# New slot tables for the first and last head group of each half, and bank-by-bank copies of the output passes

**Profiler page.** One profiled execution on the slowest core, in us unless ns is written; L12 is line 12 of the kernel. 1 busy time (PEld: TensorE's weight loads), 2 busy tenths in 40 slices (PEclk: granted clock), 3 DMA queues, 4 the chain that ended last, 5 costly groups with the idle time before them and its releaser, 6 DMA issues.

```text
span 3086.5 us, 45067 instructions
## 1 busy us (share of the span) xinstructions
PE 2997.4 (97%) x14352; PEld 2353.0 (76%) x14352; DVE 2120.4 (69%) x2710; ACT 1758.4 (57%) x3728; POOL 750.1 (24%) x575
## 2 busy tenths in 40 slices
PE   8989999999999988989999999999998999999998
PEld 7767777777777767767777777777776888877787
DVE  7657566675667566757566666767666878677877
ACT  5566575757666565575665757575665232233443
POOL 4222231231322245423132312312124000001112
PEclk9999999999999999999999999999998999999999
DMA  3434343433434253434352425334343444456665
GB/s 133 149 117 154 109 154 102 167 122 123 153 109 168 95 175 120 169 106 133 112 172 99 163 92 176 123 123 153 109 147 135 161 143 143 145 188 213 211 215 180
DMA packets 125528, 444.86 MB, mean 144 GB/s; under 512 B 17488, under 2 KB 21712, under 8 KB 109008
## 3 DMA queue, kind: packets, MB, share of 16 engines
q1 hardware_dynamic: 117552, 423.14, 40.4%
q0 software_dynamic: 4096, 14.68, 1.2%
q10 hardware_dynamic: 3744, 5.51, 0.5%
HBM read 397.86 MB, written 45.42 MB: 144 GB/s over the span
## 4 chain that ended last, share of the span: by engine, by line
PE 43%; DVE 4%; issue 3%; DMA 2%; ACT 2%; POOL 1%; SPq 0%; DVEq 0%; POOLq 0%; ACTq 0%
PE bank L1112 7%; PE bank L1114 7%; PE bank L1113 7%; PE bank L1374 5%; PE bank L1376 5%; PE bank L1375 5%; PE bank L1153 4%; DMA acc<-in_w_out 1%; PE bank L1125 1%; DVE units L887 1%; PE bank L1139 1%; DVE x_lo L1368 1%; DVE x_lo L1369 1%; DVE acc L846 0%; ACT x_hi L1360 0%
## 5 line engine op out<-in xcount | busy, mean ns | idle before, releaser
L1112 PE MATMUL bank<-x_hi,w_hi 128*128 128x512 f32 x2576 | 1020.9, 396 | 18.8 <-DVE w_lo L828 9.4
L1114 PE MATMUL bank<-x_hi,w_lo 128*128 128x512 f32 x2576 | 1002.4, 389 | 0.0
L1113 PE MATMUL bank<-x_lo,w_hi 128*128 128x512 f32 x2576 | 1002.1, 389 | 0.0
L846 DVE SCALAR_TENSOR_TENSOR acc<-bank,conv_w,acc 128x511 f32<-128x511 f32 (+2 forms) x576 | 430.3, 747 | 294.1 <-ACT acc L618 267.1
L1112 PEld LDWEIGHTS bank<-x_hi,w_hi 128*128 128x128 f32 x2576 | 484.9, 188 | 135.2 <-issue 21.7
L1114 PEld LDWEIGHTS bank<-x_hi,w_lo 128*128 128x128 f32 x2576 | 484.7, 188 | 102.6
L1113 PEld LDWEIGHTS bank<-x_lo,w_hi 128*128 128x128 f32 x2576 | 485.2, 188 | 94.4
L618 ACT ACTIVATE acc<-bank,tap_par 128x512 f32<-128x512 f32 x192 | 148.6, 774 | 512.0 <-PE bank L1114 346.0
L1374 PE MATMUL bank<-x_hi 128*128 128x512 f32 x1008 | 394.6, 391 | 10.1 <-DVE x_lo L1369 6.9
L1375 PE MATMUL bank<-x_lo,x_hi 128*128 128x512 f32 x1008 | 392.9, 390 | 0.0
L1376 PE MATMUL bank<-x_hi,x_lo 128*128 128x512 f32 x1008 | 392.7, 390 | 0.0
(11 more groups left out here) (164 smaller groups left out, 3337.5 us busy)
## 6 DMA issues: line engine op xcount, KB each, us to landing
units<-cum_scratch SPq DMA_DIRECT2D x128, 1280.0 KB, 6.7
w_raw<-in_w_in SPq DMA_DIRECT2D x160, 512.0 KB, 3.6
xbc<-y_scratch SPq DMA_DIRECT2D x128, 512.0 KB, 3.6
y_scratch<-gate SPq DMA_DIRECT2D x32, 1024.0 KB, 5.7
acc<-in_w_out SPq DMA_DIRECT2D x128, 256.0 KB, 3.8
xbc<-in_x SPq DMA_DIRECT2D x16, 512.0 KB, 5.8
units<-in_x SPq DMA_DIRECT2D x16, 512.0 KB, 3.7
rstd_b<-rc_scratch SPq DMA_DIRECT2D x32, 256.0 KB, 4.6
```

Source lines behind the costliest of these rows:

```text
L846: dve.scalar_tensor_tensor(acc[:, s % 2, back:], bank_proj[s % 2][:, 0:SEQ - back], mix.conv_w[:, at, m, 3 - back:4 - back], acc[:, s % 2, ...
L1112: pe.matmul(out, w_hi[m % 2][:, k, :], hi, start=(k == 0), stop=False)
L1113: pe.matmul(out, w_hi[m % 2][:, k, :], lo, start=False, stop=False)
L1114: mm = pe.matmul(out, w_lo[m % 2][:, k, :], hi, start=False, stop=(k == KT - 1))
```

**Starting point.**

| what | value |
|---|---|
| time, median of 3 | 3085.62 us (3083.61 to 3089.78) |
| the profiled execution: its time, its span | 3087.98 us, 3086.5 us |
| granted TensorE clock, mean over the span | 0.989 |
| TensorE matmuls busy | 2997.4 us (97%) |
| VectorE busy | 2120.4 us (69%) |
| ScalarE busy | 1758.4 us (57%) |
| GpSimd busy | 750.1 us (24%) |
| HBM traffic | 444.86 MB, mean 144 GB/s |

**Task.**

```python
def _layernorm(x, axis=-1, eps=1e-05): ...          # (x - mean) / sqrt(var + eps)

# x is (4, 512, 1024) f32; H=64 heads of P=64, N=128, G=8 groups, K=4
proj = einsum('bld,pd->blp', xn, in_proj_w)
gate, hbc, dt = proj[..., :I], proj[..., I:I + CONV_DIM], proj[..., -H:]
xBC = silu(causal_conv4(hbc, conv_weight) + conv_bias)
x, Bm, Cm = split(xBC)
dt_p = softplus(dt + dt_bias);  dA = exp(dt_p * -exp(A_log))
state = state * dA_t[..., None, None] + (dt_p * x)[..., None] * B_t[:, :, None, :]   # scan over 512
y_t   = einsum('bhpn,bhn->bhp', state, C_t)
y = ys + x * D
var = mean(yg * yg, axis=-1);  yn = yg * rsqrt(var + EPS) * norm_weight   # yg: y in 8 groups of 512
yn = yn * silu(gate)
s = einsum('bli,di->bld', yn, out_proj_w)

# second branch on xn (n=4 streams of 256): logits of x_norm, 50 Sinkhorn iterations on a 4x4 per token,
x_mixed = einsum('btij,btjc->btic', H_res, streams(xn))
f = x_mixed + (einsum('btnc,btn->btc', streams(xn), H_pre) @ W_branch) * H_post
out = x + s * silu(f)
```

**Change tried.**

- FIRST: the decays of units 5 and 7 are loaded one slot earlier, the exponentials of unit 7's first half too, and the score products (`attn`) of units 4 to 7 stand one slot earlier (19, 20, 22, 23 become 18, 19, 21, 22).
- LAST: decay loads of units 0 to 3 and 5, 7 are earlier; exponentials of units 2 to 7 are placed anew, mostly later, and the score product of unit 2 one slot later; `norm` and all that follows it stands one slot later.
- The two squares of a pair stand in two slots instead of one, in all plans.
- In the last group of all, GpSimd issues the y stores itself; SyncE no longer does. TensorE runs that group's remaining slots up to `norm` (the multiplication of its last pair, units 6 and 7) ahead of the first output products. The second pair of output k-tiles is loaded into spare SBUF space with semaphores of its own.
- Front of the second half: VectorE takes the low parts of the transposed x one step earlier, and one layer-norm statistic one step later. Two semaphores of the statistics become one.
- Output passes: the last product of each bank signals, ScalarE copies banks 0 to 3 and VectorE 4 to 7, each as its bank ends, instead of even and odd banks after the whole pass.

The diff, cut:

```diff
...
-    def __init__(self, cb, load, exp, attn, turn, mult, gate_from, norm_after):
+    def __init__(self, cb, load, exp, attn, turn, mult, gate_from):
         self.cb, self.bc = cb, [s + 1 for s in cb]
         self.load, self.exp, self.attn, self.turn, self.mult = load, exp, attn, turn, mult
-        self.square = [s + 1 for s in mult]
+        self.square = [s + 1 + u % SEQS for u, s in enumerate(mult)]
         self.gate = [max(s + 1, gate_from + 1 + u) for u, s in enumerate(mult)]
-        self.norm = [s + norm_after for s in mult[-SEQS:]]
+        self.norm = [s + 3 for s in mult[-SEQS:]]
         self.var = [s + 1 for s in self.norm]
...
-FIRST = Plan(cb=[9, 11], load=[9, 10, 12, 13, 16, 17, 19, 20],
-             exp=[10, 11, 12, 13, 13, 14, 15, 16, 17, 17, 18, 18, 20, 20, 21, 21],
-             attn=[12, 14, 16, 17, 19, 20, 22, 23], turn=[13, 13, 15, 15, 18, 18, 20, 20],
-             mult=[15, 15, 18, 18, 20, 20, 23, 23], gate_from=CONV_SLOTS, norm_after=3)
+FIRST = Plan(cb=[9, 11], load=[9, 10, 12, 13, 16, 16, 19, 19],
+             exp=[10, 11, 12, 13, 13, 14, 15, 16, 17, 17, 18, 18, 20, 20, 20, 21],
+             attn=[12, 14, 16, 17, 18, 19, 21, 22], turn=[13, 13, 15, 15, 18, 18, 20, 20],
+             mult=[15, 15, 18, 18, 20, 20, 23, 23], gate_from=CONV_SLOTS)
 LATER = Plan(cb=[4, 6], load=[5, 6, 9, 10, 13, 14, 17, 18],
              exp=[6, 7, 8, 9, 10, 11, 12, 13, 14, 15, 16, 17, 18, 19, 20, 21],
              attn=[8, 10, 12, 14, 16, 18, 20, 22], turn=[8, 8, 11, 11, 15, 15, 19, 19],
-             mult=[11, 11, 15, 15, 19, 19, 23, 23], gate_from=CONV_SLOTS, norm_after=3)
-LAST = Plan(cb=[4, 6], load=[5, 6, 8, 9, 12, 13, 15, 16],
-            exp=[6, 7, 8, 9, 9, 10, 11, 12, 13, 13, 14, 15, 16, 16, 17, 18],
-            attn=[8, 10, 11, 13, 15, 16, 18, 19], turn=[8, 8, 11, 11, 14, 14, 17, 17],
-            mult=[11, 11, 14, 14, 17, 17, 20, 20], gate_from=CONV_SLOTS, norm_after=2)
+             mult=[11, 11, 15, 15, 19, 19, 23, 23], gate_from=CONV_SLOTS)
+LAST = Plan(cb=[4, 6], load=[4, 5, 6, 7, 12, 12, 15, 15],
+            exp=[6, 7, 8, 9, 10, 11, 12, 12, 14, 14, 15, 15, 17, 17, 18, 18],
+            attn=[8, 10, 12, 13, 15, 16, 18, 19], turn=[8, 8, 11, 11, 14, 14, 17, 17],
+            mult=[11, 11, 14, 14, 17, 17, 20, 20], gate_from=CONV_SLOTS)
 DRAIN = max(LAST.store) + 1
...
 STAGE = [XT, XT + 1, 0, 1, 2, XT, XT + 1, 3]
 LN_STEPS = 4
-STATS_AT = [{t: [0, 1, 2] if t == 0 else [t + 2] for t in range(NT - 2)}, {0: [4], 2: [5], 3: [6], 5: [7]}]
+STATS_AT = [{t: [0, 1, 2] if t == 0 else [t + 2] for t in range(NT - 2)}, {1: [4], 2: [5], 3: [6], 5: [7]}]
 SCALE_AT = [{t: [0, 1] if t == 0 else [t + 1] for t in range(NT - 1)}, {2: [4], 3: [5], 4: [6], 6: [7]}]
...
                 sp.wait_ge(rstd_stored[q], 16 * (g + 1))
                 sp.dma_start(rstd_b[:, q, :], d["rc"][q].partition_broadcast(P)).then_inc(rstd_loaded[q], 16)
-            for q in due(plan.store, s):
+            for q in due([] if ends_all(half, plan) else plan.store, s):
                 sp.wait_ge(scaled, SEQS * g + q + 1)
...
             groups(sp, step, half)
         for j in range(2):
+            sp.wait_ge(multiplied, UNITS * HALVES * GROUPS - 2)
             output.load(sp, 0, 1, j)
-        drain(piece, HALVES - 1, SLOTS, min(LAST.store))
         for j in range(2):
             output.load(sp, 0, 2, j)
-            drain(piece, HALVES - 1, min(LAST.store) + j, min(LAST.store) + j + 1)
+        drain(piece, HALVES - 1)
     def all_stored(eng):
         for q in range(SEQS):
-            eng.wait_ge(stored[q], 16 * HALVES * GROUPS)
+            eng.wait_ge(stored[q], 16 * (HALVES * GROUPS - 1))
+            eng.wait_ge(end_stored[q], 16)
             eng.wait_ge(rstd_stored[q], 16 * HALVES * GROUPS)
...
             for q in due(plan.scale, s):
                 scale(g, q)
+                if ends_all(half, plan):
+                    pool.wait_ge(scaled, SEQS * g + q + 1)
+                    pool.dma_start(d["y"][half, (GROUPS - 1) * XT:GROUPS * XT, :, q * SEQ:(q + 1) * SEQ].rearrange("k p i -> p k i"),
+                                   gate[:, :, q * SEQ:(q + 1) * SEQ]).then_inc(end_stored[q], 16)
...
                 for i in STATS_AT[half].get(t, []):
                     stats_of(half, i)
-                if half == 0 or t:
-                    low(half, 2 * (t - half))
-                    low(half, 2 * (t - half) + 1)
+                low(half, 2 * t)
+                low(half, 2 * t + 1)
                 if half:
...
                     dve.wait_ge(params_done, 5)
                     dve.wait_ge(masks, 5)
-            if half:
-                low(half, 2 * NT - 2)
-                low(half, 2 * NT - 1)
             conv(half * GROUPS, 0, 0)
...
             front(half)
             groups(pe, step, half)
+        drain(piece, HALVES - 1, SLOTS, LAST.norm[0])
         pe.wait_ge(dtx_done, UNITS * HALVES * GROUPS)
         pe.wait_ge(bc_done, SEQS * HALVES * GROUPS)
         pe.wait_ge(gate_taken, GATE_SLOTS * HALVES * GROUPS)
         first_products(0, (3, 4, 7, 0, 1))
-        drain(piece, HALVES - 1, SLOTS, LAST.norm[0])
         first_products(1, (3, 4, 7, 0, 1))
...
         self.w_hi = [[mix.x_hi[:, i, 512 * n:512 * (n + 1)] for i in range(2)] for n in range(2)]
         self.w_lo = [[mix.x_lo[:, i, 512 * n:512 * (n + 1)] for i in range(2)] for n in range(2)]
+
+        spare = [mix.units[:, 2 * SPAN * b:2 * SPAN * b + DM + 512] for b in (0, 1)]
+        self.y_ahead, self.w_ahead = [b[:, 0:DM] for b in spare], [b[:, DM:] for b in spare]
         self.k_loaded = [sem("k_loaded0"), sem("k_loaded1")]
+        self.ahead_loaded = [sem("ahead_loaded0"), sem("ahead_loaded1")]
         self.k_hi, self.k_split, self.k_done = sem("k_hi"), sem("k_split"), sem("k_done")
-        self.evacuated = [sem("evacuated_even"), sem("evacuated_odd")]
+        self.evacuated = [sem("evacuated_low"), sem("evacuated_high")]
...
         return not (p == 0 and isinstance(i, int) and i < 2)
+    def ahead(self, p, i):
+        return p == 0 and isinstance(i, int) and i == 1
+
+    def raw(self, p, i, j):
+        return (self.y_ahead[j], self.w_ahead[j]) if self.ahead(p, i) else (self.y_raw[:, j, :], self.w_raw[:, j, :])
+
     def load(self, sp, p, i, j):
-        need(sp, self.k_split, OT * p + 2 * i + j - 1)
-        sp.dma_start(self.y_raw[:, j, :], self.d["y"][p // 2, 2 * i + j]).then_inc(self.k_loaded[j], 16)
-        sp.dma_start(self.w_raw[:, j, :], self.d["w_out"][p % 2, 2 * i + j]).then_inc(self.k_loaded[j], 16)
+        loaded = self.ahead_loaded[j] if self.ahead(p, i) else self.k_loaded[j]
+        if p == 0 and isinstance(i, int) and i == 2:
+            sp.wait_ge(self.k_split, j + 1)
+        elif not (p == 0 and isinstance(i, int) and i < 2):
+            sp.wait_ge(self.k_split, OT * p + 2 * i + j - 1)
+        y, w = self.raw(p, i, j)
+        sp.dma_start(y, self.d["y"][p // 2, 2 * i + j]).then_inc(loaded, 16)
+        sp.dma_start(w, self.d["w_out"][p % 2, 2 * i + j]).then_inc(loaded, 16)
     def split_hi(self, act, p, i, j):
         kk = OT * p + 2 * i + j
-        act.wait_ge(self.k_loaded[j], 32 * ((OT // 2) * p + i + 1))
+        if self.ahead(p, i):
+            act.wait_ge(self.ahead_loaded[j], 32)
+        elif p == 0 and isinstance(i, int) and i == 0:
+            act.wait_ge(self.k_loaded[j], 32)
+        else:
+            act.wait_ge(self.k_loaded[j], 32 * ((OT // 2) * p + i))
         if self.reused(p, i):
             act.wait_ge(self.k_done, kk - 1)
         n = self.pair(p, i)
-        act.activation(self.y_hi[n][j], self.y_raw[:, j, :], ACT.Copy)
-        act.activation(self.w_hi[n][j], self.w_raw[:, j, :], ACT.Copy).then_inc(self.k_hi, 1)
+        y, w = self.raw(p, i, j)
+        act.activation(self.y_hi[n][j], y, ACT.Copy)
+        act.activation(self.w_hi[n][j], w, ACT.Copy).then_inc(self.k_hi, 1)
...
         return pe.matmul(self.bank[t][:, :], self.y_lo[n][j][:, toks], self.w_hi[n][j], start=False, stop=last)
-    def products(self, pe, p, i, j, tiles=range(NT), first=False, last=False, done=True):
+    def products(self, pe, p, i, j, tiles=range(NT), first=False, last=False, done=True, each=None):
         pe.wait_ge(self.k_split, OT * p + 2 * i + j + 1)
         for t in tiles:
             if first and p:
-                pe.wait_ge(self.evacuated[t % 2], NT // 2 * (p - 1) + t // 2 + 1)
+                by, place = divmod(t, NT // 2)
+                pe.wait_ge(self.evacuated[by], NT // 2 * (p - 1) + place + 1)
             mm = self.product(pe, p, i, j, t, first, last)
+            if each is not None and t < NT - 1:
+                mm.then_inc(each, 1)
         if done:
...
     F_PARTS = ((0, 6), (6, 14), (14, NS * NS), (0, 0))
+    def bank_ended(eng, p, t):
+
+
+        if t < ENDED:
+            eng.wait_ge(bank_done, ENDED * p + t + 1)
+        else:
+            eng.wait_ge(k_done, OT * (p + 1))
+        if p == 2:
+            eng.wait_ge(s_mul, t + 1)
+
```

(35 more changed lines are left out.)

**Predicted.** TensorE was taken to bound the kernel, with matmuls busy for 97% of the span. Gains of 18 + 14 + 2 = 34 us took 3085.6 us to 3052 us, with a range of 3036 to 3073 us.

**After the run.** Change in run time: -1.5%.

The changed kernel takes 3037.49 us (median of 5, 3033.15 to 3043.36) against 3085.62 us: a ratio of 0.9847, 95% interval 0.9831 to 0.9863, or 48 us less. The profiled execution has a span of 3035.4 us, 51.1 us under the one of before.

The account below looks back on a forecast made before the run.

Parts of the forecast that it names:

- first groups: First group of each half: score products one slot earlier win back most of TensorE's lost time, 9 us a half, 18 us.
- last groups: Last group of each half: earlier loads and moved exponentials win 14 of 37 us of idle time and lost clock.
- the copies: Output passes: TensorE waits 3.3 us in all for a bank's copy; copying bank by bank takes away 2 us.
- two stretches: First groups: 30 us with 7.3 us idle, 3.3 us lost clock; 15 us with 5.7 us idle, 3.5 us lost clock.
- four stretches: Last groups: 110 us holding 20.0 us of TensorE idle time and 17.2 us of lost clock, 37 us together.
- the later `norm`: Last groups: a norm one slot later, named among the reasons to expect only 14 of the 37 us; no own size.
- the new order of low parts: Front of the second half: low parts start earlier, counted toward the 14 us of the last groups; no own size.
- The risk that did not come: Last groups: last pair ahead of output costs TensorE about 10 us more each; first groups give nothing; 3105 us; slower, chance 0.05.

**Why the prediction was right on the direction and 14 us short.**

The forecast was 3052 us from 3085.6 us, a gain of 34 us: 18 in the first groups of the two halves, 14 in the last groups, 2 at the changes of output pass. Measured were 3037.49 us, 48 us less, and in the profiled executions 25.0, 24.2 and 3.4 us at the three places, less 1.5 us elsewhere. The time lies only 1.5 us inside the lower end of the range (3036 us), and one of the five executions, with 3033.15 us, lies below it: the width of the range held it, since all three terms were too small.

**The main cause.** TensorE was busy for 97% of the span, and all of the gain is time in which it had waited, or ran at a lower clock beside a wait: idle time fell from 89.1 to 52.5 us, and the same matmuls took 2982.9 instead of 2997.4 us. The waits came from other engines' program order. At the end of a first group ScalarE ran two squares in a row, the second held 1.46 us by GpSimd, and only then split the next weight tile; VectorE, idle for 8.01 us until that split, did the score product behind it, and TensorE waited 6.29 us. With the score products of a first group put back one slot later in the changed kernel, TensorE's wait for them came back at 4.1 us in each and 6.2 and 5.3 us were lost again; with the whole table of the first groups put back, 7.2 and 6.5 us of the 12.4 and 12.6 us gained. In the last groups ScalarE waited for decays that had been loaded late (5.7 us in the first half, 3.4 us in the second, and none after the change); with that group's table of loads, exponentials and products put back 6.2 and 5.3 us of the 12.0 and 12.2 us were lost.

**Right: where.** That everything would lie in the first and last groups and the changes of output pass held: the eight groups between them that were compared moved by 1.0 us together.

**Right: the copies.** The 3.3 us that TensorE had waited for a bank's copy were read as the whole of what could be won, and 2 us expected; 3.4 us came at the three changes of pass, and 0.4 us of that wait are left. The copies were not tried alone; the place of the gain and the wait speak for them.

**Short: first groups, 18 us against 25.0.** The step said that both products of the last pair stood among the next group's convolutions and that one slot earlier they would find VectorE free. Moving them one slot was right, but the reason given missed. VectorE was not short of room: right ahead of the stretch in which it was busy for 14.86 of 15 us it had been idle for 8.01 us, in both halves, since the split of a weight tile stood ahead of the product in its program and ScalarE was late with its part. Of the 7.3 us that TensorE waited there, 6.29 us were for this first product, and one slot earlier it stands ahead of the split. The size of the term, 9 us a half, was read from two stretches that held 7.3 and 5.7 us of idle time and 3.3 and 3.5 us of lost clock, 19.8 us in all, so that even all of it could not give 25.0. In each first group TensorE had waited three times for score products, 9.9 us in all, and the first of the three, 2.56 us at 187 us (and again at 1364 us), lies ahead of both stretches. It is gone after the change. These two waits, 5.1 us, are most of what was missing. The term also had no place for the squares, but beside the new tables they are small: with both squares in one slot again the first groups still gained 11.0 and 11.3 us, only 1.4 and 1.3 us less. The two parts overlap: squares in two slots alone, on the kernel before, gave 3.2 and 6.1 us in the first groups and made the kernel 14 us faster in all (3071.90 us, ratio 0.9951).

**Short: last groups, 14 us against 24.2.** The forecast counted 37 us of idle time and lost clock in four stretches there, and booked 38% of them. In the two stages whole (1018.1 to 1353.8 us and 2194.8 to 2411.3 us before, 1006.0 to 1329.7 us and 2158.4 to 2362.7 us after) TensorE's idle time fell from 34.8 to 18.1 us, and its matmuls took 7.5 us less. So the 37 us were no ceiling: they left out idle time between and beside the stretches, and counted clock lost under idle time, which costs nothing by itself. Here the squares were missing: put back into one slot in the changed kernel they cost 5.5 us at the seam of the halves, as ScalarE's waits for GpSimd's sums grew from 2.8 to 9.8 us there. And the later `norm`, which the forecast counted as a cost, goes with them: with squares in two slots and `norm` in its old slot TensorE waited 4.9 us for the sums at the seam, against 1.6 us in the changed kernel, and 5.6 of 7.1 us gained were lost again. The squares and the later `norm` were not tried together without the rest, so this pairing is read from the waits. For the first half, tables (6.2 us) and squares (5.5 us) put back one at a time lost 11.7 of 12.0 us; since parts overlap, this does not show that the new order of low parts at the front of the second half, on which the forecast counted, gave nothing, and it was not tried alone. For the second half, tables (5.3), squares (1.9) and the last pair ahead of the output (0.9) make 8.1 of 12.2 us. The rest, about 4 us, is not traced to one part: the separate loads of the second output pair and GpSimd's own stores of y were not tried alone.

**The risk that did not come.** The forecast feared that the last pair, put ahead of the output products, would make TensorE wait 10 us more in each last group. Only the second half's last group has the output behind it, so that risk stood in one place and not in two. TensorE does wait for that pair's score product there, 4.4 us at the longest, but the 6.6 us wait for the last gate tile went. With the old order that wait is back at 6.1 us, and the kernel took 3041.14 us, 3.7 us more with overlapping intervals, so what the order is worth stays open.

**What to carry to other kernels.**

When an engine waits, follow the chain two or three engines back in their program order: the score product was late because of a weight split, this because of a square, this because of one shared buffer and a sum on GpSimd. A change that touches that chain at two points must not be summed by its parts: here the squares were worth 3 to 6 us a first group alone and 1.4 us beside the new table. To size a wait, take all of its occurrences in the stage, and not only the stretch that looks worst. And price a wait of TensorE with the clock: beside 36.6 us of idle time the change won 14.5 us of matmul time.

**What the runs showed of the hardware.**

In the output passes VectorE splits each k-tile with a subtraction of 128x1024 and one of 128x512, both with two inputs in SBUF. With no GpSimd work beside them they take 1.2 and 0.68 us. In four of the five kernels made from the changed one, one of the two took 5.6 to 6.7 us at the start of the output. The timelines of VectorE and GpSimd with the first groups' products late:

```profile
2348.22 6.18 DVE L1392 TENSOR_TENSOR x_lo<-xbc,x_hi 128x1024 fp32r<-128x1024 f32 x1 [3.70 <-ACT x_hi L1383]
```

```profile
2348.28 5.03 POOL L495 TENSOR_TENSOR gate<-gate,rstd_b 128x512 f32<-128x512 f32 x4
```

with the last pair behind the first output products:

```profile
2337.03 5.57 DVE L1393 TENSOR_TENSOR x_lo<-acc,x_hi 128x512 fp32r<-128x512 f32 x1
```

```profile
2337.05 4.99 POOL L495 TENSOR_TENSOR gate<-gate,rstd_b 128x512 f32<-128x512 f32 x4
```

and of the changed kernel:

```profile
2337.19 1.23 DVE L1392 TENSOR_TENSOR x_lo<-xbc,x_hi 128x1024 fp32r<-128x1024 f32 x1 [2.74 <-ACT x_hi L1383]
2338.33 1.78 DVE L1393 TENSOR_TENSOR x_lo<-acc,x_hi 128x512 fp32r<-128x512 f32 x1
```

```profile
2338.21 5.76 POOL L495 TENSOR_TENSOR gate<-gate,rstd_b 128x512 f32<-128x512 f32 x4
```

In the first two, the subtraction stood until GpSimd's run of four products had ended; in the first TensorE then waited 3.1 us for it, and in the four kernels 5 to 6 us were lost there. In the changed kernel the long subtraction began 1.0 us ahead of GpSimd's run and took its usual 1.23 us, and the next, recorded 0.12 us behind the start of the run, took 1.78 us, about 1 us more than undisturbed. The kernel with the whole table of the first groups put back has the same picture (0.12 us behind, 1.79 us). The four slow ones are recorded 0.02 to 0.63 us ahead of the run. So a shift of a few tenths of a microsecond between two engines decides over 5 us, and the profiled run of the changed kernel fell on the good side, which is luck; how often its other executions do is open, and so is how much of its spread of 3033 to 3043 us this makes. The Trainium skill, "SBUF — State Buffer", "SBUF: two separate sides", says that a VectorE instruction with two SBUF inputs and a GpSimd instruction that reads SBUF lock a shared port pair for a whole instruction, and that whoever starts first gets it. The full block agrees with the 6.18 us. The order does not show: the record has VectorE start first and yet stand through four GpSimd instructions, and GpSimd's times are rough.
